# Rotary partners by transfer, a maxima split on GpSimd and one packed normalisation in an adaLN transformer block

**Trace summary.** The page is one execution under the profiler, slowest core; times in us unless marked ns, Lnnn a source line. Parts: engine busy times, 40 slices in busy tenths (PEclk is TensorE's granted clock), DMA queues, the critical chain, the costliest instruction groups (busy, mean ns, idle before and its releaser), DMA issues.

```text
span 394.4 us, 9452 instructions
## 1 busy us (share of the span) xinstructions
PE 363.6 (92%) x2989; PEld 205.1 (52%) x2989; DVE 304.1 (77%) x706; ACT 242.1 (61%) x479; POOL 152.5 (39%) x221
## 2 busy tenths in 40 slices
PE   4676898999999999999999999998999999999995
PEld 3531343444544444445444444433458888888883
DVE  2699868889889898898898988899365667666652
ACT  3200457678777786787777867878664455454542
POOL 7647216427346165273372562801302112222100
PEclk9955579999999999999999999999999999999998
DMA  6916103033032131230321312300000000000001
GB/s 182 284 49 206 35 1 96 22 76 81 24 89 60 33 93 25 68 93 7 86 65 28 93 40 53 88 7 3 9 2 0 27 27 0 27 27 27 27 12 43
DMA packets 35365, 21.79 MB, mean 55 GB/s; under 512 B 3200, under 2 KB 34960, under 8 KB 35216
## 3 DMA queue, kind: packets, MB, share of 16 engines
q1 hardware_dynamic: 35344, 21.52, 20.4%
HBM read 4.99 MB, written 2.11 MB: 18 GB/s over the span
## 4 chain that ended last, share of the span: by engine, by line
PE 75%; DVE 8%; ACT 8%; issue 4%; DMA 2%; POOL 2%; ACTq 1%; POOLq 0%; DVEq 0%; SPq 0%
PE OT L1024 13%; PE S L1012 13%; PE S L1131 8%; PE S L1132 8%; PE PA L967 7%; PE S L989 4%; PE PB L1036 4%; DVE NMAX L682 3%; ACT PT L492 3%; PE PA L1051 2%; ACT OTS L497 2%; PE PA L977 2%; PE S L1121 2%; PE PB L1140 2%; PE PB L1141 2%
## 5 line engine op out<-in xcount | busy, mean ns | idle before, releaser
L492 ACT ACTIVATE PT<-S 128x512 f32<-128x512 f32 x256 | 145.9, 600 | 54.6 <-PE S L1012 53.3
L682 DVE TENSOR_REDUCE NMAX<-S 128x2 f32<-128x512 f32 x256 | 166.3, 685 | 12.6 <-PE S L989 10.0
L989 PE MATMUL S<-ST 64*128 64x256 bf16 x512 | 96.5, 290 | 2.2 <-DVE NMAX L682 2.1
L1012 PE MATMUL S<-ST 64*128 64x256 bf16 x512 | 93.3, 278 | 4.0 <-ACT PT L492 2.2
L1024 PE MATMUL OT<-PT,VS 128*32 128x256 f32 x1024 | 82.7, 396 | 0.5 <-ACT PT L492 0.5
L1012 PEld LDWEIGHTS S<-ST 64*128 64x128 bf16 x512 | 31.7, 95 | 72.5 <-issue 36.6
L813 DVE SCALAR_TENSOR_TENSOR LO<-S,HI 128x512 fp32r<-128x512 f32 x64 | 41.7, 686 | 34.8 <-ACT HI L568 34.0
L341 POOL TENSOR_TENSOR QK<-TURNED 128x512 f32<-128x512 f32 x14 | 17.7, 1267 | 107.9 <-DVE TURNED L675 107.9
L568 ACT ACTIVATE HI<-S 128x512 fp32r<-128x512 f32 x60 | 32.8, 605 | 37.9 <-PE S L1132 37.9
L1131 PE MATMUL S<-HI,W 128*128 128x512 f32 x128 | 51.6, 403 | 0.0
L1132 PE MATMUL S<-LO,W 128*128 128x512 f32 x128 | 50.5, 394 | 0.0
(11 more groups left out here) (116 smaller groups left out, 477.0 us busy)
## 6 DMA issues: line engine op xcount, KB each, us to landing
ST<-QKP SPq DMA_DIRECT2D x96, 128.0 KB, 2.5
out<-OUT SPq DMA_DIRECT2D x8, 256.0 KB, 2.1
X<-in_x SPq DMA_DIRECT2D x1, 1024.0 KB, 8.8
GA<-gate_rows SPq DMA_DIRECT2D x1, 1024.0 KB, 5.2
ST<-MROW SPq DMA_DIRECT2D x16, 64.0 KB, 2.0
ST<-NOROW SPq DMA_DIRECT2D x12, 64.0 KB, 2.1
ROPE<-in_rope SPq DMA_DIRECT2D x1, 512.0 KB, 4.7
X<-in_x SPq DMA_DIRECT2D x1, 512.0 KB, 6.2
```

The lines of the kernel that those rows point to most:

```text
L492: act.activation(PT[:, h % (2 * QUAD), :, :], S2[h % 2][:, :, :], ACT.Exp).then_inc(exp_ready, 1)
L682: dve.tensor_reduce(NMAX[:, b.pair, :, h % 2, h // 2], S1[s1_bank(h)][:, :, :], AX.X, ALU.max, negate=True).then_inc(max_ready, 1)
L989: ins = pe.matmul(S1[s1_bank(h)][:, t, :], rows[:, 0, t * LANES:(t + 1) * LANES], rows[:, 1, :], start=True, stop=True)
L1012: ins = pe.matmul(S2[h % 2][:, t, :], rows[:, 1, t * LANES:(t + 1) * LANES], rows[:, 0, :], start=True, stop=True)
```

**Timings so far.**

| what | value | where it stands |
|---|---|---|
| median of 3 runs | 396.35 us (395.37 to 398.07) | times |
| profiled execution | 396.53 us, span 394.4 us, mean granted clock 0.953 | times, page |
| busy | PE 363.6 (92%), DVE 304.1 (77%), ACT 242.1 (61%), POOL 152.5 (39%) us | page, part 1 |
| busy from 120 to 220 us | PE 97.65, PEld 47.16, DVE 89.21, ACT 76.16, POOL 50.00 us | busy time by stretch |
| DMA share of the 16 engines from 120 to 220 us | 0.23, 57 GB/s | busy time by stretch |
| chain that ended last | PE 75%, DVE 8%, ACT 8%, issue 4%, DMA 2%, POOL 2% | page, part 4 |
| POOL's idle time before L341 (QK), 120 to 220 us | 55.1 us in 7 waits for TURNED (L675) | waits |

**Task.**

```python
# x: (16, 256, 128); 16 heads of 8; per batch six modulation rows from silu(c) @ wmod
h = layernorm(x) * (1 + ca) + sa
q = apply_rope((h @ w_q.T).reshape(b, s, 16, 8))      # pairs (even, odd) of each head:
k = apply_rope((h @ w_k.T).reshape(b, s, 16, 8))      # out_r = tr*cos - ti*sin, out_i = tr*sin + ti*cos
v = (h @ w_v.T).reshape(b, s, 16, 8)
att = softmax(q k^T / sqrt(8))
x = x + ga * (att v) @ w_o.T
h = layernorm(x) * (1 + cb) + sb                      # then three layers with weights +1 or -1
x = x + gb * ffn(concat(h, -h))                       # 256 -> 512 -> 512 -> 128, relu between
```

**Modification.** Three pieces of work are done in another way.

1. Before, q and k are each projected twice, with plain weights and with weights whose rotary partners are swapped (w[:, 0] and w[:, 1]); VectorE multiplies the 512 columns of q and then those of k by cosine and signed sine, and GpSimd adds the halves. After, batches 3 to 15 are projected once (256 columns for q, 256 for k, in one PSUM bank). One VectorE instruction reads them twice and writes the 2 x 512 columns of cosine and sine products. The rows are now ordered so that rotary partners lie 32 partitions apart, and four transfers on the sync queue, each of 32 partitions x 2 x 256 floats (64 KB), swap the sine products into SWAPPED. GpSimd subtracts SWAPPED from the cosine products. Batches 0 to 2 keep the doubled projections. The single transfer wait in front of the rotation takes the place of the wait for turned_k.
2. The four small operations that split the negated maxima into three bf16 parts move from VectorE (head 8) to GpSimd, between the gated weights and the rotation. The casts are written there as additions of a tile of zeros.
3. The attention output is turned back to rows in one go at head 3 (eight transposes, with a permuted identity PICK that puts the used 36 columns of 128 first, so that both row tiles fit in one PSUM bank), normalised by one reciprocal and one product, and turned again at head 6. Before, this went in two halves at heads 3 and 7, and back at head 10. The tail of the last batch is reordered to fit.

```diff
 LEAD = 7
 
 
-PE_AT = dict(values=(4, 6, 8, 9, 13, 15), turn_x=7, q=8, k=9, v=11, turn_max=11, turn_y0=3, turn_y1=7, turn_y_back=10, out=15)
-ACT_AT = dict(normalise=4, modulate=7, copy_v=13, copy_ot0=9, copy_ot1=1, copy_mt=11, copy_yt=10)
+PE_AT = dict(values=(4, 6, 8, 9, 13, 15), turn_x=7, qk=8, v=11, turn_max=11, turn_y=3, turn_y_back=6, out=15)
+ACT_AT = dict(normalise=4, modulate=7, copy_v=13, copy_ot0=9, copy_ot1=1, copy_mt=11, copy_yt=7)
 FIRST_AT = dict(turn=2, blocks=(6, 7, 10, 11))
-DVE_AT = dict(y0=4, y1=7, q=8, k=9, split=8, add=15)
+DVE_AT = dict(y=4, turn=8, add=15)
 
 
 class Batch:
...
                 wait(sp, mT_copied, b.count(1, 1))
                 sp.dma_start(slot_rows(b, MAX_SLOT)[:, :, 0, :], MROW[:, :]).then_inc(mrows_ready[b.slot], 16)
 
+            def swap(b):
+
+                wait(sp, turned_k, b.count(1, 1))
+                for at, source in ((0, 32), (32, 0), (64, 96), (96, 64)):
+                    sp.dma_start(SWAPPED[at:at + 32, :, :], TURNED[source:source + 32, :, SEQ:2 * SEQ]).then_inc(swapped, 16)
+
             def clear_max_rows(b):
 
                 wait(sp, s2_ready, b.count(HEADS, -(RING - 1) * HEADS))
...
             def iteration(b):
                 if b.plus(3).exists() and (b.known is None or b.known + 3 >= RING):
                     clear_max_rows(b.plus(3))
+                if b.plus(3).exists():
+                    swap(b.plus(3))
                 if b.plus(1).exists():
                     max_rows(b.plus(1))
                 if b.plus(3).exists():
...
                 wait(pool, ln_step, b.count(3, 3))
                 pool.tensor_tensor(LN[:, 3, :], LN[:, 2, :], LN[:, 1, :], ALU.mult).then_inc(ln_ready, 1)
 
+            def rotated(b, dst):
+
+                if b.known in (0, 1, 2):
+                    return pool.tensor_tensor(dst, TURNED[:, :, 0:SEQ], TURNED[:, :, SEQ:2 * SEQ], ALU.add)
+                return pool.tensor_tensor(dst, TURNED[:, :, 0:SEQ], SWAPPED[:, :, :], ALU.subtract)
+
             def rotate_and_split(b):
-                wait(pool, turned_k, b.count(1, 1))
+                if b.known in (0, 1, 2):
+                    wait(pool, turned_k, b.count(1, 1))
+                else:
+                    wait(pool, swapped, b.count(64, -2 * 64))
                 wait(pool, part3, b.count(1, 0))
-                pool.tensor_tensor(QK[:, :, :], TURNED[:, :, 0:SEQ], TURNED[:, :, SEQ:2 * SEQ],
-                                   ALU.add).then_inc(sum_ready, 1)
+                rotated(b, QK[:, :, :]).then_inc(sum_ready, 1)
                 first_part(b)
                 wait(pool, sum_ready, b.count(1, 1))
                 wait(pool, part1, b.count(1, 1))
...
                     before = b.plus(-2)
                     wait(pool, stack_ready[before.slot], stacked(before))
                 wait(pool, s2_ready, b.count(HEADS, -(RING - 1) * HEADS))
-                pool.tensor_tensor(QKP[b.pair][:, :, 0, :], TURNED[:, :, 0:SEQ], TURNED[:, :, SEQ:2 * SEQ],
-                                   ALU.add).then_inc(part1, 1)
+                rotated(b, QKP[b.pair][:, :, 0, :]).then_inc(part1, 1)
 
             def second_part(b):
                 pool.tensor_tensor(QKP[b.pair][:, :, 1, :], QK[:, :, :], QKP[b.pair][:, :, 0, :],
                                    ALU.subtract).then_inc(part2, 1)
+
+            def split_max(b):
+                wait(pool, max_ready, b.count(HEADS, HEADS))
+                wait(pool, mT_ready, b.count(1, 0))
+                if b.known == 0:
+                    pool.wait_ge(npart_set, 2)
+                nm = NMAX[:, b.pair]
+                part = NPART[:, :, :].rearrange("p t (a c n) -> p t a c n", a=2, c=SLOTS)
+                pool.tensor_tensor(part[:, :, :, 0, :], nm, NZERO[:, :, :, :], ALU.add).then_inc(mpart_step, 1)
+                wait(pool, mpart_step, b.count(3, 1))
+                pool.tensor_tensor(NREST[:, :, :, :], nm, part[:, :, :, 0, :], ALU.subtract).then_inc(mpart_step, 1)
+                wait(pool, mpart_step, b.count(3, 2))
+                pool.tensor_tensor(part[:, :, :, 1, :], NREST[:, :, :, :], NZERO[:, :, :, :], ALU.add).then_inc(mpart_step, 1)
+                wait(pool, mpart_step, b.count(3, 3))
+                pool.tensor_tensor(part[:, :, :, 2, :], NREST[:, :, :, :], part[:, :, :, 1, :],
+                                   ALU.subtract).then_inc(mparts_ready, 1)
 
             def gate_weights(b):
...
                     layer_norm(b.plus(3))
                 if b.plus(-1).exists():
                     gate_weights(b.plus(-1))
+                if b.plus(1).exists():
+                    split_max(b.plus(1))
                 if b.plus(3).exists():
                     rotate_and_split(b.plus(3))
...
             row_ones(3)
             pool.memset(NOROW[:, :], 0.0).then_inc(norow_set, 1)
             constants(3)
+            split_max(Batch(0, 0))
             iteration(Batch(0, 0))
             pool.wait_ge(wo_loaded, 16)
             pool.wait_ge(ga_loaded, 16)
...
                                    FHHI[:, :].bitcast(f32), ALU.subtract).then_inc(f_hlo, 1)
 
             gate_weights(Batch(0, 12))
+            split_max(Batch(0, 14))
             gate_weights(Batch(0, 13))
             f_norm(0)
+            split_max(Batch(0, 15))
             gate_weights(Batch(0, 14))
             h_low(0)
             f_norm(1)
...
             def copy_ot(b, half):
                 wait(act, pv_ready, b.count(4, 2 * half + 2))
-                wait(act, y_turned, b.count(2, 0))
+                wait(act, y_turned, b.count(1, 0))
                 act.activation(OTS[:, 2 * half:2 * half + 2, :], OT[:, :, :],
                                ACT.Copy).then_inc(ot_copied, 1)
...
             copy_ot(last, 1)
             f_mod(1)
             f_relu(0, 1, 0)
+            copy_yt(last)
             f_relu(0, 1, 1)
-            copy_yt(last)
             f_relu(0, 1, 2)
             f_relu(0, 1, 3)
             for kb in range(BLOCKS):
...
                 wait(dve, k_ready, b.count(1, 1))
                 dve.tensor_tensor(TURNED[:, 1, :], projection_bank(b, "k")[:, :], ROPE[:, 1, :], ALU.mult).then_inc(turned_k, 1)
 
+            def turn_qk(b):
+                wait(dve, k_ready, b.count(1, 1))
+                wait(dve, sum_ready, b.count(1, 0))
+                wait(dve, part1, b.count(1, 0))
+                qk = PA[:, :].rearrange("p (a t) -> p a t", a=2).unsqueeze(2).to_broadcast([LANES, 2, 2, SEQ])
+                dve.tensor_tensor(TURNED[:, :, :].rearrange("p a (r t) -> p a r t", r=2), qk,
+                                  ROPE[:, :, :].rearrange("p a (r t) -> p a r t", r=2), ALU.mult).then_inc(turned_k, 1)
+
             def maximum(b, h):
 
                 wait(dve, s1_ready, b.count(HEADS, h + 1))
...
                 dve.tensor_reduce(NMAX[:, b.pair, :, h % 2, h // 2], S1[s1_bank(h)][:, :, :], AX.X, ALU.max,
                                   negate=True).then_inc(max_ready, 1)
 
-            def split_max(b):
-                wait(dve, max_ready, b.count(HEADS, HEADS))
-                wait(dve, mT_ready, b.count(1, 0))
-                if b.known == 0:
-                    dve.wait_ge(npart_set, 1)
-                nm = NMAX[:, b.pair]
-                part = NPART[:, :, :].rearrange("p t (a c n) -> p t a c n", a=2, c=SLOTS)
-                dve.tensor_copy(part[:, :, :, 0, :], nm).then_inc(mpart_step, 1)
-                wait(dve, mpart_step, b.count(3, 1))
-                dve.tensor_tensor(NREST[:, :, :, :], nm, part[:, :, :, 0, :], ALU.subtract).then_inc(mpart_step, 1)
-                wait(dve, mpart_step, b.count(3, 2))
-                dve.tensor_copy(part[:, :, :, 1, :], NREST[:, :, :, :]).then_inc(mpart_step, 1)
-                wait(dve, mpart_step, b.count(3, 3))
-                dve.tensor_tensor(part[:, :, :, 2, :], NREST[:, :, :, :], part[:, :, :, 1, :],
-                                  ALU.subtract).then_inc(mparts_ready, 1)
-
-            def normalise_y(b, t):
-                wait(dve, y_turned, b.count(2, t + 1))
-                if t == 0:
-                    wait(dve, yT_ready, b.count(1, 0))
-                y = PB[:, :].rearrange("p (h c) -> p h c", c=32)
-                dve.reciprocal(RDEN[:, t, :], y[:, :, HEAD_DIM]).then_inc(rden_ready, 1)
-                wait(dve, rden_ready, b.count(2, t + 1))
-                dve.tensor_tensor(YN[:, t, :].rearrange("p (h d) -> p h d", d=HEAD_DIM), y[:, :, 0:HEAD_DIM],
-                                  RDEN[:, t, :].unsqueeze(2).to_broadcast([LANES, HEADS, HEAD_DIM]),
-                                  ALU.mult).then_inc(y_normed, 1)
+            def normalise_y(b):
+                wait(dve, y_turned, b.count(1, 1))
+                wait(dve, yT_ready, b.count(1, 0))
+                y = PB[:, 0:TILES * HEADS * (HEAD_DIM + 1)].rearrange("p (n c) -> p n c", c=HEAD_DIM + 1)
+                dve.reciprocal(RDEN[:, :, :].rearrange("p t h -> p (t h)"), y[:, :, HEAD_DIM]).then_inc(rden_ready, 1)
```

(91 more changed lines are left out.)

**After the run.** Slower: a run takes 7.6% more time than it did.

The changed kernel takes 427.05 us (median of 4 runs, 424.77 to 431.48) against 395.94 us before: a ratio of 1.076, 95% interval 1.068 to 1.083. It is slower, as forecast, but by 31 us and not by 17, above the upper end of the range (423).

A forecast was written before the change was run, and what follows sets the result against it. A loop through GpSimd's queue, 17.0 us against 14.5 of TensorE work, was to bound the kernel: 1.45 us over 15.57, twelve times, 17 us; start and end add 1 to 2, about 1 returns; 413 us, range 402 to 423.

The forecast's parts named there:

- Two dropped projections give back 1.06 us of TensorE's time a batch: TensorE, steady loop: two of four f32 projection matmuls, 404 ns each, go; alone, 13 batches would return 13 to 14 us.
- A second loop with 0.7 us of spare time takes over: GpSimd ends the LayerNorm terms at 175.39, ScalarE starts at 176.09; the rotation ahead of them now waits for four transfers.
- The loop at 17.0 us: Projection to projection: product 1.4, issues 1.6, landing 2.0, GpSimd 7.4, normalising to projection 4.2 to 4.6, semaphores 0.3 us.
- Full clock throughout: Attention loop: 17.0 us a batch with no term for TensorE's clock, though TensorE would wait each batch, between heads 4 and 8.
- Start and end together cost 1 us: First split of maxima on GpSimd and last stack's late landing add 1 to 2 us; less VectorE end work returns about 1.
- Split and packed normalisation off the path: Split of the maxima on GpSimd and packed normalisation of the attention output: both claimed to lie off the path; no size given.
- The strongest way to the other side, transfers together within 2 us: Four swap transfers land together, ScalarE's slack takes the rest, loop under TensorE's 14.5 us: 384 us; faster by over 1%: 0.10.

**Why the direction was right and the size wrong.**

The changed kernel took 427.05 us against 395.94 us. The main cause is a loop through GpSimd's in-order queue, which the swap transfers made longer than TensorE's work: rotation of batch b+3, LayerNorm terms of b+4 behind it, normalising, projection, rotary product, four transfers, rotation of b+4. At full clock it measures 17.25 us a batch, against 15.57 us before, when TensorE's work set the pace. Three other things come on top: TensorE's clock falls behind its waits, the first swap delays the start, and a few transfers land late. Computing the LayerNorm terms one iteration earlier, and leaving all else of the change in place, brought the kernel from 427.05 to 401.64 us.

The steps of the forecast, one by one:

- **Two dropped projections give back 1.06 us of TensorE's time a batch: nearly right, and worth nothing as written.** Over four whole steps at full clock TensorE is busy 14.55 us a batch, against 15.26 before; in the changed kernel it has idle time instead. The gain could only be collected once the loop was opened: with the terms early, the transposes back at head 8 and two of the four transfers issued by GpSimd, a batch takes 14.60 us, 0.97 less than before the change, and the kernel 387.55 us, 2.4% less.
- **A second loop with 0.7 us of spare time takes over: right.** It was found by following GpSimd's row of LayerNorm terms to ScalarE's start, not by shares of busy time: GpSimd is busy 39% before and after.
- **The loop at 17.0 us: nearly right, 17.25 measured.** GpSimd 7.38 (forecast 7.4), normalising to projection 4.39 (4.2 to 4.6), product 1.22 (1.4), and from the product's end to the rotation 4.13 (1.6 for three issues, 2.0 to land and some semaphore time); the issues took 0.64 us each behind one another and not 0.54. Twelve times 0.25 is 3 us. That the issues count was shown by one transfer of the same bytes in place of four, its rows not swapped: 1.5 us less a batch, 397.01 us. The Trainium skill, "DMA: Bandwidth & Descriptors", section "Anatomy of one DMA — SWDGE (gpsimd) path", gives a fixed cost of about 2.0 us, most of it completion, for a transfer that GpSimd issues. The runs agree in the total: the 64 KB transfers that GpSimd issued in two kernels landed after 2.2 us, those of the sync queue after 2.0 to 2.4; none shows what it consists of.
- **Full clock throughout: this step failed, and it is the largest part of the miss.** The sum took 17 us for every batch and had no term for the clock, though it said that TensorE will wait each batch. In fact TensorE waits each batch for ScalarE, and behind that gap it is often granted half its clock: 0.50 from 215 to 218 us after doing 0.24 us of work in 1.7 us, and 0.94 over the attention loop, where the kernel before has 1.00. Steps above 17.25 us come to 8.1 us (1.5 us above 15.57 before); 6.9 us of them lie in steps at 0.82 to 0.91, between the LayerNorm terms and the end of the projections. Five useless matmuls in the gap returned 4.6 us (427.05 to 422.40). It costs more in other arrangements: with the two transposes moved out of the gap the kernel took 436.33 us, and 427.56 with the gap filled; with the single projection and the swap as the only part of the change 441.07 (a ratio of 1.104), and 426.27 filled (1.079). Filling doesn't make them equal to the changed kernel filled (422.40), so 4 to 5 us of their excess are not the clock. The Trainium skill, "TensorE: Matmul & The Clock Gate", section "HAM oscillation — how this bites in real kernels", tells of a kernel whose wait recurs with each tile and each time lets the clock fall. The trace agrees only in part: with a wait in each of twelve steps the clock fell in seven, and five ran at 1.00.
- **Start and end together cost 1 us: mis-sized, 5.3 us.** The forecast counted the first split of the maxima here and not the first swap. The first rotation comes 4.8 us later: it starts 5.46 us behind its product in place of 0.08, while the product itself ends 0.6 us sooner. The split isn't to blame: alone it moved the first rotation by 0.2 us. Nothing was given back: from there on the loop, not TensorE, sets the pace, so a delay of the first turn stays to the end. At the last batch TensorE waits 1.23 us for the stack, as forecast.
- **Split and packed normalisation off the path: half right.** The split alone changes nothing (396.21 us). With the swap undone and the other two parts kept the kernel takes 402.37 us, 16.10 us a batch, since TensorE waits in order for the packed normalisation at head 6; moving the transposes back to head 8 returned about 3 of these 6.4 us (0.3 us a batch; the intervals of the two totals overlap), and the rest is not placed. In the changed kernel the transposes at head 6 even help by breaking up the gap: at head 8 the kernel took 9 us more.
- **The strongest way to the other side, transfers together within 2 us: did not happen.** They take 4.1 us. The kernel does get faster, at 387.55 us, but only with two issues fewer behind one another on the sync queue, the terms out of the loop and the transposes back at head 8.

So 14 us of miss are about 3 us for the loop's length, 6 to 7 us for steps above it, most of it the clock (the matmuls in the gap alone returned 4.6), and 4 us for start and end. Direction and loop were no luck: both were worked out ahead and measured as such. The range took no account of the clock.

Left open: why the swap lands 1.0 to 1.7 us late in single early steps (one of 17 to 19 us near 120 us in each of the kernels with early terms but without swaps from GpSimd, one of 18.9 us in the changed kernel with the gap filled); and why the clock falls behind some gaps and not behind others of the same length (in the kernel with the transposes moved, a gap of 2.48 us at 182 us was followed by 0.50, one of 2.46 us at 258 us by full clock).

**What to carry to other kernels.**

Before adding latency to a side engine's work, write down the loop that closes through that engine's program order, with all that stands behind the new wait, and compare it with the pace of the busiest engine: here 0.7 us of slack met 4.1 us of transfers, and a batch took 1.7 us longer. When a latency can't be shortened, move independent work of the same queue in front of it, and spread issues over queues that are waiting anyway. If the sum says that TensorE will wait once per batch, add a term for the clock behind the gap, count the new latency once more for the first turn, and expect parts of a change not to add up.

**What the runs showed of the hardware that I had not expected.**

- Useless work made the kernel faster: ten dummy matmuls a batch in the swap-alone kernel took it from 441.07 to 426.27 us, the granted clock from 180 to 250 us being 1.00 with them.
- Two short gaps went with a better clock than one long gap: with the two transposes back between them the clock over the attention loop is 0.94, without them 0.91. The kernels differ by 9 us (427.05 and 436.33), and by 5 us with the gaps filled (422.40 and 427.56), so about 4 us are the clock.
- An issue of a 64 KB transfer from GpSimd holds it for 0.53 to 0.58 us and lands after 2.2 us, no worse than the sync queue's 0.65 us and 2.4 us in the same kernels (2.0 us where the sync queue issues all four). An issue from ScalarE, which is busy, held its queue for 0.54 us and gained nothing (403.52 us, against 402.15 with that issue on the sync queue).
